# Two 3x3 convolutions on TensorE: 128x128 blocks with two zero quadrants, or four 64x64 quadrants

## The diff under test

For each pair of stripes and each tap four matmuls of 64x64 weights are issued in place of two of 128x128. The one for stripe i of the pair and batch half r takes rows 64r to 64r+63 of the array and of the padded copy, and writes partitions 64i to 64i+63 of bank r of the pair. A bank of a pair so holds one batch half of both stripes, in place of both halves of one stripe; the second convolution undoes the exchange. TensorE waits for both padded copies of the pair before it starts. In the first convolution padded copies and banks are four deep instead of two, and VectorE and ScalarE work in turns of two stripes in front and two in back, four stripes ahead.

```diff
-        qpad = [sb(f"quant_padded{u}", [128, IMG, H + 2, W + 2], BF16) for u in range(2)]
+        qpad = [sb(f"quant_padded{u}", [128, IMG, H + 2, W + 2], BF16) for u in range(4)]
...
+        def pipelined(eng, front, back):
+            for v in range(4):
+                front(v, v)
+            with eng.Fori(0, NS // 4 - 1) as turn:
+                for v in range(0, 4, 2):
+                    for u in range(v, v + 2):
+                        front(4 * turn + 4 + u, u)
+                    for u in range(v, v + 2):
+                        back(4 * turn + u, u)
+            for v in range(4):
+                back(NS - 4 + v, v)
...
-        conv_ps = [bank[0], bank[1]]
+        conv_ps = bank[0:4]
...
             def quant_pad(l, s, u):
                 dve.wait_ge(q_chain.sem, s + l * NS + 1)
-                dve.wait_ge(cv_rdy, s + l * NS + 1)
+                if l:
+                    dve.wait_ge(cv_rdy, s - u % 2 + NS + 2)
+                elif not isinstance(s, int) or s >= 4:
+                    dve.wait_ge(cv_rdy, s - u % 2)
...
-            def conv(l, s, u):
-                pe.wait_ge(qp_rdy, s + l * NS + 3)
+            def conv_pair(l, p, v=0):
+                wait_apart(pe, qp_rdy, 2 * p + l * NS + 4)
                 if l == 0:
-                    pe.wait_ge(c1_rdy, s + 1)
+                    if not isinstance(p, int):
+                        wait_apart(pe, c1_rdy, 2 * p)
                 else:
-                    pe.wait_ge(x1_rdy, s + 1)
+                    wait_apart(pe, x1_rdy, 2 * p + 2)
                 for t in range(TAPS):
                     ky, kx = divmod(t, 3)
-                    ins = mm(conv_ps[u][:], wblk[:, l, t, :], qpad[u][:, :, ky:ky + H, kx:kx + W],
-                             start=t == 0, stop=t == TAPS - 1)
-                ins.then_inc(cv_rdy, 1)
+                    for i in range(2):
+                        for r in range(2):
+                            k = slice(64 * r, 64 * r + 64)
+                            ins = mm(conv_ps[2 * v + r][64 * i:64 * i + 64, :], wblk[k, l, t, k],
+                                     qpad[2 * v + i][k, :, ky:ky + H, kx:kx + W], start=t == 0, stop=t == TAPS - 1)
+                            if t == TAPS - 1 and i == 1:
+                                ins.then_inc(cv_rdy, 1)
...
-            pipelined(pe, lambda s, u: conv(0, s, u), lambda s, u: None, NS)
-            keep_busy(10, bank[2])
+            conv_pair(0, 0, 0)
+            conv_pair(0, 1, 1)
+            with pe.Fori(1, NP // 2) as two:
+                for v in range(2):
+                    conv_pair(0, 2 * two + v, v)
+            keep_busy(10, bank[4])
             pair_up(1)
-            keep_busy(18, bank[2])
+            keep_busy(18, bank[4])
```

More of the change, by code:

```diff
@@ L658, in affine @@
                 act.wait_ge(qp_rdy, s + l * NS + 1)
-                nc.scalar.activation(qt[u][:], stripe(cb if l else yb, s), ACT.Relu,
+                nc.scalar.activation(qt[u % 2][:], stripe(cb if l else yb, s), ACT.Relu,
                                      bias=aff[:, l, 1:2], scale=aff[:, l, 0:1]).then_inc(q_rdy, 1)
@@ L668, in _ @@
             act.wait_ge(aff_rdy, 1)
-            pipelined(act, lambda s, u: affine(0, s, u), keep_conv1, NS)
+            pipelined(act, lambda s, u: affine(0, s, u), keep_conv1)
             act.wait_ge(bva_rdy, 2)
@@ L688, in pads @@
                     act.wait_ge(round_rdy, s + NS + 1)
-                    act.wait_ge(cv_rdy, s + NS + 1)
+                    act.wait_ge(cv_rdy, 2 * p + NS + 2)
                     nc.scalar.activation(qpad[u][:, :, 1:H + 1, 1:W + 1],
@@ L940, in quant_round @@
                 dve.wait_ge(q_rdy, s + l * NS + 1)
-                V.tensor_scalar(qt[u][:], qt[u][:], LEVELS, ROUND, ALU.min, ALU.add).then_inc(q_chain.sem, 1)
+                V.tensor_scalar(qt[u % 2][:], qt[u % 2][:], LEVELS, ROUND, ALU.min, ALU.add).then_inc(q_chain.sem, 1)
             def quant_pad(l, s, u):
                 dve.wait_ge(q_chain.sem, s + l * NS + 1)
-                dve.wait_ge(cv_rdy, s + l * NS + 1)
+                if l:
+                    dve.wait_ge(cv_rdy, s - u % 2 + NS + 2)
+                elif not isinstance(s, int) or s >= 4:
+                    dve.wait_ge(cv_rdy, s - u % 2)
                 V.tensor_scalar(qpad[u][:, :, 1:H + 1, 1:W + 1],
-                                qt[u][:].rearrange("p (i a b) -> p i a b", i=IMG, a=H), -ROUND, None,
+                                qt[u % 2][:].rearrange("p (i a b) -> p i a b", i=IMG, a=H), -ROUND, None,
                                 ALU.add).then_inc(qp_rdy, 1)
@@ L963, in _ @@
             batch_norm(0, 1.0)
-            pipelined(dve, lambda s, u: quantise(0, s, u), stats1, NS)
+            pipelined(dve, lambda s, u: quantise(0, s, u), stats1)
             batch_norm(1, 1.0 / (LEVELS * LEVELS))
@@ L1339, in logits @@
                 ins.then_inc(lg_rdy, 1)
-            def conv_pair(p):
-                for u in range(2):
-                    conv(1, 2 * p + u, u)
             def stack_weights(p):
@@ L1383, in route @@
                 if not last:
-                    conv_pair(p + 2)
-            conv_pair(0)
+                    conv_pair(1, p + 2)
+            conv_pair(1, 0)
             turn_rows(0)
             logits(0)
-            conv_pair(1)
+            conv_pair(1, 1)
             pairs(pe, route)
```

## The program it belongs to

```python
x = x + _L0_conv_ref(_ln_c(x), ...)          # below
t = _to_tokens(x)
t = t + _L0_ffn_ref(_ln_t(t), ...)           # router, top 2 of 8 experts, silu(h1) * h3, w2
x = _from_tokens(t, x)

def _L0_conv_ref(x, gamma1, beta1, w1, gamma2, beta2, w2, pat):
    m = pat.astype(jnp.float32)
    out = conv3x3(quant_act(batchnorm(x, gamma1, beta1)), quant_weight(w1) * m)
    out = conv3x3(quant_act(batchnorm(out, gamma2, beta2)), quant_weight(w2) * m)
    return out + x
```

## Baseline

| what | value |
|---|---|
| median of 3 runs | 842.06 us (838.06 to 842.35) |
| profiled execution: time of the fastest run, and span of the profile | 838.06 us, 838.0 us |
| busy over the span: PE, DVE, ACT, POOL | 92%, 67%, 59%, 65% |
| 62 to 95 us (first convolution), of 33 us: PE, DVE, ACT busy; mean PE clock | 32.95, 22.28, 18.81 us; 1.00 |
| 115 to 127 us (routing begins), of 12 us: PE, DVE busy; mean PE clock | 8.17, 7.77 us; 0.72 |
| 139 to 151 us (routing), of 12 us: PE, DVE, POOL busy; mean PE clock | 9.31, 10.58, 9.02 us; 1.00 |
| ACT in the first convolution: affine (L659), copy of the bank (L664) | 0.81, 0.60 us each |
| POOL indirect DMAs of rows (L553) and of results (L563) | 256 and 270, about 0.98 us each, some 0.3 us apart |
| first and last convolution matmul; first expert matmul | 62.1, 194.2; 227.7 us |

### One profiled run, no edit

The page is one execution under the profiler, slowest core; times in us unless marked ns, Lnnn a source line. Parts: engine busy times, 40 slices in busy tenths (PEclk is TensorE's granted clock), DMA queues, the critical chain, the costliest instruction groups (busy, mean ns, idle before and its releaser), DMA issues.

```text
span 838.0 us, 17914 instructions
## 1 busy us (share of the span) xinstructions
PE 774.5 (92%) x5003; PEld 444.2 (53%) x5007; DVE 562.4 (67%) x1462; ACT 491.8 (59%) x1071; POOL 540.8 (65%) x564
## 2 busy tenths in 40 slices
PE   8979978886899999999999999999999999999834
PEld 6744465564354545454545455454545457777523
DVE  5976678888566666666666666666767566666445
ACT  5836458775166666666666666666666566666400
POOL 3520027777777777777777777777777777777610
PEclk9969989897999999999999999999999999999955
DMA  8760023343244443333334343433333346666179
GB/s 197 138 111 1 0 62 102 115 136 110 80 131 134 123 122 115 112 116 112 114 113 121 108 124 106 129 112 116 113 114 115 104 134 183 185 180 185 62 273 327
DMA packets 84227, 105.55 MB, mean 126 GB/s; under 512 B 27061, under 2 KB 57966, under 8 KB 84176
## 3 DMA queue, kind: packets, MB, share of 16 engines
q1 hardware_dynamic: 60688, 79.27, 32.5%
q0 software_dynamic: 19136, 21.54, 9.1%
q10 hardware_dynamic: 4352, 4.20, 1.5%
HBM read 73.90 MB, written 27.30 MB: 121 GB/s over the span
## 4 chain that ended last, share of the span: by engine, by line
PE 80%; DVE 8%; issue 4%; DMA 3%; SPq 2%; ACT 2%; DVEq 0%; POOL 0%; POOLq 0%; ACTq 0%
PE bank L1432 40%; PE bank L1447 22%; PE bank L1312 6%; PE bank L1413 3%; DMA conv_all<-result_rows 2%; PE bank L1405 2%; SPq L492 1%; PE bank L1234 1%; PE bank L1247 1%; PE bank L1252 1%; PE bank L1263 1%; PE bank L1337 1%; PE bank L1330 1%; DMA x_all<-in_x 1%; DVE stats L1011 1%
## 5 line engine op out<-in xcount | busy, mean ns | idle before, releaser
L553 POOL DMA_INDIRECT expert_rows<-y_and_rows,slot_all x256 | 249.4, 974 | 144.2 <-issue 77.1
L1165 DVE TENSOR_TENSOR conv_all<-conv_all,bank 128x512 f32<-128x512 f32 x340 | 233.6, 688 | 151.5 <-ACT conv_all L747 149.2
L1432 PE MATMUL bank<-xT,w 64*128 64x512 f32 (+1 forms) x1608 | 324.7, 534 | 0.4 <-DVE conv_all L1165 0.4
L747 ACT ACTIVATE conv_all<-bank 128x512 f32<-128x512 f32 x340 | 203.2, 598 | 117.0 <-PE bank L1432 117.0
L1432 PEld LDWEIGHTS bank<-xT,w 64*128 64x128 f32 x1608 | 143.7, 185 | 170.3 <-DVE conv_all L1165 86.2
L563 POOL DMA_INDIRECT result_rows<-conv_all,dest_all x142 | 140.1, 987 | 47.1 <-issue 40.9
L1447 PE MATMUL bank<-conv_all,w 128*64 128x256 f32 x1240 | 161.7, 384 | 1.2 <-DVE tile_map L1134 1.2
L1447 PEld LDWEIGHTS bank<-conv_all,w 128*64 128x64 f32 x1240 | 91.1, 136 | 51.7 <-issue 12.7
L758 ACT ACTIVATE xT<-bank 64x256 f32<-64x256 f32 x272 | 103.3, 380 | 18.6 <-PE bank L1405 16.2
L765 ACT ACTIVATE conv_all<-bank 128x256 f32<-128x256 f32 x68 | 26.2, 385 | 85.6 <-PE bank L1447 85.6
L563 POOL DMA_INDIRECT result_rows<-squares,dest_all x64 | 63.2, 987 | 19.5 <-issue 18.6
(11 more groups left out here) (247 smaller groups left out, 882.9 us busy)
## 6 DMA issues: line engine op xcount, KB each, us to landing
w<-expert_w SPq DMA_DIRECT2D x68, 384.0 KB
w<-expert_w SPq DMA_DIRECT2D x68, 192.0 KB
conv_all<-expert_rows SPq DMA_DIRECT2D x56, 136.0 KB
x_all<-in_x SPq DMA_DIRECT2D x16, 256.0 KB, 4.0
x_all<-y_and_rows POOLq DMA_DIRECT2D x16, 256.0 KB, 4.3
expert_rows<-y_and_rows,slot_all POOLq DMA_INDIRECT x256
y_and_rows<-result_rows SPq DMA_DIRECT2D x8, 512.0 KB, 10.2
conv_all<-result_rows SPq DMA_DIRECT2D x8, 512.0 KB, 11.0
```

The costliest lines, as they stand in the source:

```text
L553: nc.gpsimd.indirect_dma_start(xs, bass.IndirectOffsetOnAxis(ap=slot_all[:, s, k * GH + g:k * GH + g + 1], axis=0), rows_all[:, s, g, :], ...
L747: nc.scalar.activation(sbuf[k % 3], h1_ps[k % 3][:], ACT.Silu).then_inc(silu_rdy, 1)
L1165: V.tensor_tensor(hbuf[k], sbuf[k % 3], h3_ps[k % 3][:], ALU.mult).then_inc(mul_rdy, 1)
L1432: ins = mm(ps[k % 3][:, rows_], w[half, cols], xT[u][half, rows_], start=True, stop=True)
```

## On the chip

Change in run time: -1.2%.

The kernel went from 840.11 us (median of 4 runs, 838.06 to 842.35) to 830.17 us (829.62 to 830.81): a ratio of 0.9881, 95% interval 0.9862 to 0.99, about 10 us less.

What follows compares the result with a forecast made beforehand. The prediction took TensorE to pace the first convolution, then VectorE at about 1.6 us a stripe after the change. Gains of 6.5 us there and 2.4 in the second convolution sum to 8.9, 842 to 833 us, range 826 to 841.

Steps and rivals of the forecast that it cites:

- That four quadrants run together: Both convolutions' matmuls: a tap's four quadrants run at once, 0.25 us a tap, about 2.3 us a pair in place of 4.2.
- The feared other side: Both convolutions: quadrants sharing rows or columns take turns, 8.4 us a pair, about 890 us; slower by over 0.5%: chance 0.10.
- The first convolution's 6.5 us: First convolution: VectorE paces at about 1.6 us a stripe; 6.9 us gained, about 6.5 after longer fill and drain.
- The first pairs of the second convolution, 2.4 us: Second convolution, before the first positions: about 1.9 us off the second pair's 4.06, and 0.5 before the first addition.
- The 0.5 us before the first addition: Second convolution's start: 0.5 us saved before the first addition, part of the 2.4 us.
- Later pairs: Second convolution after its first pairs: most hang on VectorE's routing chain; what later pairs gain would not carry to the end.
- The clock: Loop and routing: a less busy TensorE may fall to its lower clock level, giving back 3 to 6 us.

## Afterwards

### Why the time fell by 10 us where 9 were forecast

Forecast: 842 to 833 us, as 6.5 us in the first convolution and 2.4 in the first pairs of the second. Measured: 840.1 to 830.2 us. Of the 2.8 us between 833 and 830.2, 1.9 lie in the start: the forecast took 842.06 us, the median of the three runs known then, and with the fourth it is 840.11.

**The main cause.** The first convolution was TensorE's: 32.4 us without a gap in a stage of 36.3 us. With four quadrants a pair of stripes takes 2.22 us of TensorE in place of about 4.1, VectorE becomes the pacer, and the stage takes 28.8 us: 7.5 of the 10 us. With the quadrants alone undone, and the deeper buffers and the new order kept, the kernel took 843.6 us, 13.4 more; with them undone in the second convolution alone it took 835.2. So the gain is TensorE's time and not the reordering. That TensorE no longer sets the pace is shown by a third more TensorE work in the first convolution: the kernel took no longer (828.8 us), and the stage 1.2 us more for 5.1 us of added work. The deeper buffers are needed too: with the quadrants on the old two-deep ones the kernel took 857.9 us.

**That four quadrants run together.** Right. The forecast took 0.25 us a tap and 2.3 a pair from half arrays that overlap; 36 matmuls took 2.22 us. The feared other side, quadrants taking turns at 8.4 us a pair, did not come.

**The first convolution's 6.5 us.** Right in mechanism, 1.0 short: 7.5 measured. The forecast set VectorE's 1.56 us, rounded to 1.6, against TensorE's 2.03 a stripe and took off 0.4 for a longer fill and drain. Two terms were too cautious. VectorE's 16 x 1.56 = 25.0 us against TensorE's 32.4 is 7.4 us, and not the 6.9 that the rounded 1.6 gave; and the fill and drain did not grow: the stage of 36.3 us had 3.9 us outside TensorE's 32.4, the new one has 3.8 beside VectorE's 25.0.

That this comes out so well is in part luck, for inside the loop the pace is not 1.56 but 1.83 us a stripe (VectorE starts pairs at 67.83, 71.61, 75.06 and 78.81 us). VectorE stands 0.25 us before the second statistics of each pair, which the program makes wait for the first, and 0.55 us more before every second pair, where its loop takes its next turn: in the chain of waits there stand VectorE's sequencer at the loop's line and time without any wait (71.17 to 71.61 us). What made up for it: the loop covers only 12 of the 16 stripes, and the four paddings ahead of it and the last six statistics run nearly without gaps:

```profile
85.70 2.93 DVE L960 BATCH_NORM_STATS2 bn_stats<-conv_all 128x6 f32<-128x512 f32 x4 [0.21 <-DVE bn_stats L960]
...
88.66 0.59 DVE L914 BATCH_NORM_AGGREGATE bn_moments<-bn_stats 128x2 f32<-128x96 f32 x1
```

**The first pairs of the second convolution, 2.4 us.** This step failed: 0.3 us (the lead grew from 7.43 to 7.70). The forecast read the 4.06 us of the second pair in the chain of waits as time of which 1.9 us would go, and 0.5 more before the first addition. But the chain names what came last, not by how much. Before, VectorE had the chosen experts at 114.62 + 0.29 = 114.91 us, and TensorE began the positions, which need them, at 115.10: the convolution was on the path by 0.2 us. After, the same two lines read:

```profile
107.10 0.29 DVE L1034 TENSOR_TENSOR chosen<-one_hot 128x128 bf16<-128x128 f32 x1
107.44 0.23 PE L1374 MATMUL bank<-chosen,before 128*128 128x136 bf16 x1 [0.87 <-DVE chosen L1034]
```

TensorE is ready early and waits 0.87 us for VectorE. The 0.5 us before the first addition did not come either. The changed code waits for both padded copies before it starts and finishes both banks at the end, while before, stripe 0 was added during stripe 1. From the start of the affine, TensorE took up the first rows after 105.33 - 99.44 = 5.89 us before and 97.89 - 92.00 = 5.89 us after: the faster convolution paid exactly for the lost overlap. With full-array blocks in the new order, the time from the end of the statistics to the first slots was 1.7 us longer than before (24.3 us against 22.6).

**Later pairs.** The forecast said that what they gain would not carry to the end, because GpSimd's 526 indirect DMAs begin at the first slots and hardly wait. This failed too, and made up for the step above. Two later pairs gained 1.4 and 0.9 us. In the kernel before, the granted clock fell to its lower level during the convolution inside them (6.85 and 5.63 us in place of 4.21); in the first of them VectorE waited 1.04 us for it, and in the second TensorE began the positions 0.6 us after the chosen experts were ready. A run bears this out: with blocks in the second convolution alone a pair at that level took 6.35 us against 3.71 to 4.05 in quadrants, VectorE waited for it, and the kernel took 835.2 us against 830.2. GpSimd, which has 0.3 us of issue time between its DMAs and hardly a wait, was not the limit all the same: its few waits for results, some microseconds spread over 600, became shorter. The group of its result stores after:

```profile
L561 POOL DMA_INDIRECT result_rows<-conv_all,dest_all x142 | 140.0, 986 | 44.9 <-issue 42.1 <-DVE conv_all L1182 2.2 <-DMA result_rows<-conv_all,dest_all 0.6
```

Before, the same group waited 4.7 + 1.5 us in place of 2.2 + 0.6. TensorE paces the expert tiles: from 225 to 780 us its matmuls make up 98 to 99% of the chain of waits, before and after. So what brings their start forward counts.

**The clock.** The forecast allowed 3 to 6 us for a TensorE that works less. In the loop nothing of that came (windows of the changed kernel; the clock is the value after POOL):

```profile
66.00:74.00 8.00, 5.35 (x96) 2.96 (x92) 6.58 (x14) 6.45 (x11) 0.00 (x0) 1.00 0.00 1
...
142.00:154.00 12.00, 10.73 (x99) 7.65 (x99) 10.74 (x36) 9.03 (x20) 9.26 (x10) 0.78 0.33 94
154.00:167.00 13.00, 11.65 (x103) 8.94 (x106) 11.12 (x39) 10.09 (x23) 9.95 (x11) 0.74 0.47 142
```

TensorE was busy for 67% of the first of these windows, and the clock stayed at 1.00. In the routing it fell: between 142 and 154 us it is 0.78 where it was 1.00 in the kernel before. But TensorE's slower work fit beside VectorE's, and from pair 2 to pair 6 the slots still came 12.7 to 12.8 us apart. The fear was not empty: with quadrants on the old two-deep buffers, where TensorE stopped for 3 us in each pair, the clock averaged 0.58, a pair's matmuls took 4.15 us, and the kernel took 857.9 us.

So the sum, 6.5 + 2.4 = 8.9 us, met 10 with a good first term and two steps that failed in opposite directions; the parts measured are 7.4 (the lead at the end of the first convolution), 0.3 and, in the later pairs, 2.5, so 10.2 at the first expert matmul, less 0.4 that the rest of the span gave back. That the sum came so near is therefore partly luck: 2.4 us were expected where 0.3 came, and 2.5 came where nothing was expected.

### What to carry to other kernels

Where block-diagonal weights leave half the array at zero, quadrants halved TensorE's time here, but they finish two outputs together: count what the consumers lose by waiting for the pair, and give the loop a second set of buffers: without it the engines took turns here, and the clock fell as well. An entry in the chain of waits says which engine came last; before counting its time as gain, look up when the other input of the next instruction was ready. An engine that is on the path only when its clock is low can still give a gain there.

### What the runs showed of the hardware that was not expected

Four 64x64 quadrants with different weights and data, two to each half of the rows and two to each half of the columns, ran 36 matmuls of 512 columns in 2.22 us, 0.247 us a tap, against 4.21 us for 18 full-array matmuls (0.234 us each), at the full clock. Both figures hold the tail of the last matmul. Back to back there was no loss at all: with a third more work the first pairs started 2.67 us apart (61.31, 63.98, 66.65, 69.32 us) for 48 quadrants, 0.222 us for four, and in the kernel before 144 full-array matmuls took 32.40 us, 0.225 us each. A loop in which TensorE worked 2.2 us and paused 1.0 to 1.65 us kept the granted clock at 1.00; one with pauses of 3.0 us ran at 0.58.
